# Output projection, residual, norms and small attentions per tile of 128 tokens, between the chunks of the running cross attention

**Profiler page.** One profiled execution on the slowest core, in us unless ns is written; L12 is line 12 of the kernel. 1 busy time (PEld: TensorE's weight loads), 2 busy tenths in 40 slices (PEclk: granted clock), 3 DMA queues, 4 the chain that ended last, 5 costly groups with the idle time before them and its releaser, 6 DMA issues.

```text
span 739.1 us, 13450 instructions
## 1 busy us (share of the span) xinstructions
PE 617.7 (84%) x5565; PEld 392.2 (53%) x5565; DVE 535.8 (72%) x817; ACT 410.7 (56%) x503; POOL 78.7 (11%) x84
## 2 busy tenths in 40 slices
PE   3596899899697638798999999999999999346997
PEld 3242566576475433265666666665656676223332
DVE  4566978873435756689898888989898752465997
ACT  1353788786102404465767777676767882512553
POOL 2706700000000000000000000000000000820121
PEclk9798999999868658899999999999999999755999
DMA  9304200001400000000000000000000004400000
GB/s 230 49 1 120 73 1 3 1 2 35 110 3 0 1 0 0 0 2 2 1 2 1 2 2 1 2 2 1 2 1 2 2 2 126 131 1 0 2 0 15
DMA packets 25686, 17.21 MB, mean 23 GB/s; under 512 B 14084, under 2 KB 23556, under 8 KB 25604
## 3 DMA queue, kind: packets, MB, share of 16 engines
q1 hardware_dynamic: 25621, 16.30, 8.6%
HBM read 16.02 MB, written 0.26 MB: 22 GB/s over the span
## 4 chain that ended last, share of the span: by engine, by line
PE 59%; DVE 27%; issue 5%; ACT 4%; POOL 2%; DMA 1%; SPq 0%; DVEq 0%; ACTq 0%
DVE Pl L505 6%; PE PS L336 6%; PE PS L337 6%; PE PS L338 6%; PE PS L312 6%; PE PS L351 5%; PE PS L355 4%; PE PS L353 4%; PE PS L806 4%; PE PS L390 3%; DVE mx L513 3%; DVE Qh L518 2%; PE PS L326 2%; DVE rows L691 2%; DVE Ql L1293 1%
## 5 line engine op out<-in xcount | busy, mean ns | idle before, releaser
L505 DVE TENSOR_TENSOR Pl<-pool,Ph 128x1024 f16<-128x1024 f32 (+1 forms) x136 | 167.5, 1232 | 33.8 <-ACT Ph L463 33.1
L513 DVE TENSOR_REDUCE mx<-PS 128x1 f32<-128x401 f32 (+1 forms) x272 | 152.8, 580 | 39.4 <-PE PS L312 36.2
L454 ACT ACTIVATE pool<-PS 128x1024 f32<-128x1024 f32 (+1 forms) x136 | 139.0, 1022 | 65.6 <-PE PS L338 63.7
L463 ACT ACTIVATE Ph<-pool 128x1024 f16<-128x1024 f32 (+1 forms) x136 | 143.7, 1056 | 44.0 <-PE PS L355 42.9
L351 PE MATMUL PS<-ctxNh,Ph 128*128 128x97 f16 (+1 forms) x1088 | 157.1, 206 | 8.4 <-DVE pool L549 5.9
L355 PE MATMUL PS<-ctxNh,Pl 128*128 128x97 f16 (+1 forms) x1088 | 156.8, 207 | 0.0
L353 PE MATMUL PS<-ctxNl,Ph 128*128 128x96 f16 (+1 forms) x1088 | 156.4, 205 | 0.0
L351 PEld LDWEIGHTS PS<-ctxNh,Ph 128*128 128x128 f16 (+1 forms) x1088 | 105.8, 97 | 28.5 <-ACT Ph L463 10.5
L353 PEld LDWEIGHTS PS<-ctxNl,Ph 128*128 128x128 f16 (+1 forms) x1088 | 105.6, 97 | 12.9
L336 PE MATMUL PS<-Qh,ctxTh 104*128 104x512 f16 (+3 forms) x272 | 105.7, 389 | 2.8 <-DVE Qh L518 2.8
L355 PEld LDWEIGHTS PS<-ctxNh,Pl 128*128 128x128 f16 (+1 forms) x1088 | 105.6, 97 | 0.0
(11 more groups left out here) (247 smaller groups left out, 821.7 us busy)
## 6 DMA issues: line engine op xcount, KB each, us to landing
pool<-in_ctx_dram SPq DMA_DIRECT2D x8, 432.0 KB, 3.7
ctxTh<-in_L_ffn_w_dram SPq DMA_DIRECT2D x12, 256.0 KB, 5.4
pool<-in_ctx_dram SPq DMA_DIRECT2D x8, 144.0 KB
pool<-in_L_xattn_Wq_dram SPq DMA_DIRECT2D x2, 512.0 KB, 4.5
pool<-in_L_xattn_Wo_dram SPq DMA_DIRECT2D x2, 512.0 KB, 9.3
ctxTl<-in_L_ffn_w_dram SPq DMA_DIRECT2D x4, 256.0 KB, 6.0
pool<-in_L_xattn_Wkv_dram SPq DMA_DIRECT2D x2, 384.0 KB, 8.7
ch<-in_ch_dram SPq DMA_DIRECT2D x1, 552.0 KB, 7.8
```

The costliest lines, as they stand in the source:

```text
L454: nc.scalar.activation(P32[0:n, at], PS[0:n, at], ACT.Exp).then_inc(t.sem("exp"), 1)
L463: nc.scalar.activation(Ph[0:n, at], P32[0:n, at], ACT.Copy).then_inc(t.sem("p_high"), 1)
L505: nc.vector.tensor_tensor(Pl[0:n, at], P32[0:n, at], Ph[0:n, at], ALU.subtract).then_inc(t.sem("p_low"), 1)
L513: nc.vector.tensor_reduce(mx[:, b % 2, k:k + 1], o[:, 0:t.slices[k % t.ns][1]], X, ALU.max)\
```

**Timings so far.**

| what | value |
|---|---|
| median of 3 runs | 741.57 us |
| the profiled execution, own time | 740.95 us |
| its span | 739.1 us |
| PE (TensorE matmul) busy | 617.7 us, 84% |
| DVE (VectorE) busy | 535.8 us, 72% |
| ACT (ScalarE) busy | 410.7 us, 56% |
| POOL (GpSimd) busy | 78.7 us, 11% |
| chain that ended last | PE 59%, DVE 27%, issue 5%, ACT 4%, POOL 2% |

**Computes.**

```python
def reference(x, ctx, mask, ...):
    x = x + L0_xattn(layernorm(x), ctx, ..., mask)   # q @ k.T, softmax, @ v, then out @ Wo + bo
    x = x + L0_attn(layernorm(x), ...)               # linear attention
    x = x + L0_ffn(layernorm(x), ...)                # act_qdq: one scale = max|x| over all tokens
    x = x + L1_xattn(layernorm(x), ctx, ...)
    x = x + L1_attn(layernorm(x), ...)
    x = x + L1_ffn(layernorm(x), ...)

def L0_attn(x, qkv_weight, proj_weight, proj_bias):
    qkv = relu(einsum('bnc,oc->bno', x, qkv_weight)).reshape(B, N, 3, H, D)
    q, k, v = qkv[:, :, 0], qkv[:, :, 1], qkv[:, :, 2]
    v_pad = concatenate([v, ones], axis=-1)
    vk = einsum('bnhe,bnhd->bhed', v_pad, k)
    vk_q = einsum('bhed,bnhd->bnhe', vk, q)
    return (vk_q[..., :D] / (vk_q[..., D:] + EPS)).reshape(B, N, C) @ proj_weight.T + proj_bias

def L1_attn(x, Wqk, bqk, gamma, beta, Wv, bv, rel_emb):
    qk = swish(x @ Wqk + bqk)
    q, k = qk * gamma[0] + beta[0], qk * gamma[1] + beta[1]
    v = swish(x @ Wv + bv)
    # sim = q k^T / S + relative bias, causal mask, attn = (1 + erf((sim - mu) / (std sqrt 2))) / 2
    ...

def L1_ffn(x, router_w, router_b, w1, b1, w2, b2, ow1, ob1, ow2, ob2):
    eid = argmax(softmax(x @ router_w + router_b))   # the router
    # rank of each token in its expert by a running count over all tokens, capacity 160
    ...
```

**Change tried.** The output projection, the residual, the norms and the small attention of a layer are handled per tile of 128 tokens (two sequences), as further events of the attention. A table, CHAIN, lists the events of a tile and how many steps after the tile's second sequence each one stands; those of the last tile, and those that find no step, follow the loop. The projection now has the attention rows as the stationary operand, so that its result lies with tokens on partitions and needs no transpose; the output biases enter as a product with a row of ones. In layer 1 the swish and the erf of the first three tiles are on GpSimd, those of the last on VectorE. The split of the experts is divided among four places of the last tile's chain. The loads of the layer-0 weights and of layer 1's Wv and Wo come earlier, during the loop; those of Wq and Wk of layer 1 after a norm of the last tile.

```diff
-        On = pool32[:, 3072:3072 + HEADS * TOK].rearrange("p (b h s) -> p b h s", b=B, h=HEADS)
+        On = pool32[:, 3072:3072 + 2 * ROWS].rearrange("p (h b s) -> p h b s", b=2, h=HEADS)
...
+        CHAIN = [[(0, "ho", 0), (0, "ho", 1), (1, "rows_a", 0), (1, "yT", 0), (2, "qkv", 0), (3, "kv", 0), (3, "kv", 1), (4, "nd", 0),
+                  (5, "proj", 0), (6, "rows_b", 0)],
+                 [(0, "ho", 0), (1, "ho", 1), (2, "rows_a", 0), (3, "yT", 0), (4, "qv", 0), (5, "silu", 0), (6, "sim", 0),
+                  (7, "erf", 0), (11, "av", 0), (13, "rows_b", 0), (14, "yT", 1), (15, "rlog", 0)]]
+        ZN = 21
+        UNBANKED = ("rows_a", "rows_b", "silu", "erf")
+        ON_DVE = ("ho", "kv", "nd", "proj", "rows_a", "rows_b", "sim", "av", "rlog", "bias")
+        ON_ACT = ("yT", "qkv", "qv", "erf", "sT")
...
+                if self.layer == 0:
+                    self.events[2 * n + 4].append(("sT", 0, 0))
+                else:
+                    self.events[2].append(("bias", 0, 0))
+                chain = CHAIN[self.layer]
+                spilled = []
+                for k in range(TILES - 1):
+                    for at, what, i in chain:
+                        g = (2 * k + 2) * n + 3 + at
+                        (self.events[g] if g < B * n else spilled).append((what, k, i))
+                last = [(what, TILES - 1, i) for _, what, i in chain]
+                self.after = [("rows", B - 1, half) for half in range(2)] + spilled[:1] + last[:2] + spilled[1:] + last[2:]
+                every = [("shift", 0, 0)] + [e for at in self.events for e in at] + self.after
+                self.place = {e: k for k, e in enumerate(e for e in every if e[0] not in UNBANKED)}
+                summed = [e for e in every if e[0] in ("proj", "av") or e[0] == "ho" and e[2]]
+                self.ln = {(e[1], int(e[0] != "ho")): 3 + 9 * self.layer + k for k, e in enumerate(summed)}
...
+        def pe_tile(pe, t, e, o):
+            what, k, i = e
+            c = slice(k * P, (k + 1) * P)
+            if what == "ho":
+                if i == 0:
+                    if t.layer == 0 and k == 0:
+                        pe.wait_ge(sem("small"), 16 * 4)
+                    bo = R_BO1 if t.layer else R_BO0
+                    nc.tensor.matmul(o[:, 0:D], ones1, rows1[:, bo:bo + D], start=True, stop=False)
+                    for half in range(2):
+                        pe.wait_ge(*t.free(("rows", 2 * k + 1, half)))
+                for h in range(8 * i, 8 * i + 8):
+                    ins = nc.tensor.matmul(o[:, 0:D], On[0:CD, h, :, :].rearrange("p b s -> p (b s)"), Bh[0:CD, h, :],
+                                           start=(h == 8), stop=(h % 8 == 7))
+            elif what == "yT":
+                pe.wait_ge(sem("ln_rows"), t.ln[k, i])
+                ins = nc.tensor.transpose(o[:, 0:P], yn[:, k, :], ident)
+            elif what == "sT":
+                pe.wait_ge(sem("mid"), 16 * 2)
+                for g in range(4):
+                    ins = nc.tensor.transpose(o[:, g * P:(g + 1) * P], sraw[:, g, :], ident)
+            elif what == "qkv":
+                pe.wait_ge(*t.free(("sT", 0, 0)))
+                pe.wait_ge(*t.free(("yT", k, 0)))
+                nc.tensor.matmul(o[:, 0:P], qkvT[:, 0:D], yT[:, c], start=True, stop=True)
+                ins = nc.tensor.matmul(o[:, P:P + 2 * D], yT[:, c], qkvT[:, D:3 * D], start=True, stop=True)
+            elif what == "kv":
+                pe.wait_ge(*t.free(("qkv", k, 0)))
+                r = slice(S * i, S * i + S)
+                nc.tensor.matmul(o[:, 0:P], kvrow[r, 0:D], kvrow[r, D:2 * D], start=True, stop=True)
+                ins = nc.tensor.matmul(o[:, P:P + 1], kvrow[r, 0:D], cf[r, C_ONE:C_ONE + 1], start=True, stop=True)
+            elif what == "nd":
+                for odd in range(2):
+                    pe.wait_ge(*t.free(("kv", k, odd)))
+                for at, m in ((0, kvm), (P, ksm)):
+                    for odd in range(2):
+                        ins = nc.tensor.matmul(o[:, at:at + P], m[:, odd, :], seqq[:, odd, :], start=not odd, stop=bool(odd))
+            elif what == "proj":
+                pe.wait_ge(*t.free(("nd", k, 0)))
+                nc.tensor.matmul(o[:, 0:D], ones1, rows1[:, R_PROJ:R_PROJ + D], start=True, stop=False)
+                ins = nc.tensor.matmul(o[:, 0:D], rat, projT, start=False, stop=True)
+            elif what == "bias":
+                pe.wait_ge(sem("hank"), 16)
+                ins = nc.tensor.matmul(o[:, 0:S], cf[0:S, C_FLIP:C_FLIP + P], hank[:, :], start=True, stop=True)
+            elif what == "qv":
+                pe.wait_ge(*t.free(("yT", k, 0)))
+                nc.tensor.matmul(o[:, 0:P], wqk1[:, 0, :], yT[:, c], start=True, stop=True)
+                nc.tensor.matmul(o[:, P:2 * P], ones1, rows1[:, R_BV:R_BV + D], start=True, stop=False)
+                ins = nc.tensor.matmul(o[:, P:2 * P], yT[:, c], wqk1[:, 1, :], start=False, stop=True)
+            elif what == "sim":
+                pe.wait_ge(sem("silu"), 5 * k + 4)
+                ins = nc.tensor.matmul(o[:, 0:P], kT, qT, start=True, stop=True)
+            elif what == "av":
+                pe.wait_ge(sem("silu"), 5 * k + 5)
+                pe.wait_ge(sem("z"), ZN * k + ZN)
+                ins = nc.tensor.matmul(o[:, 0:D], attnT, vr, start=True, stop=True)
+            else:
+                pe.wait_ge(*t.free(("yT", k, 1)))
+                nc.tensor.matmul(o[:, 0:EXPERTS], ones1, rows1[:, R_RB:R_RB + EXPERTS], start=True, stop=False)
+                ins = nc.tensor.matmul(o[:, 0:EXPERTS], yT[:, c], rw[:, :], start=False, stop=True)
+            return ins
...
-            ready = [slice(0, B - 2), slice(B - 2, B)]
-            pe.wait_ge(*t.free(("rows", B - 2, 0)))
-            pe.wait_ge(*t.free(("rows", B - 2, 1)))
-            pe_heads_out(t, ready[0], range(HEADS))
-            for half in range(2):
-                pe_misc(pe, t, ("rows", B - 1, half))
-            for half in range(2):
-                pe.wait_ge(*t.free(("rows", B - 1, half)))
-            pe_heads_out(t, ready[1], range(HEADS)).then_inc(sem("heads_p"), 1)
+            for e in t.after:
+                if e[0] not in UNBANKED:
+                    pe_misc(pe, t, e)
+                if e == ("ho", TILES - 1, 1) and t.layer == 0:
+                    pe.wait_ge(sem("w1_wvo"), 32)
+                    pe_weights_T(pe, "w1", (0, 1), first=4)
+                if e == ("qkv", TILES - 1, 0):
+                    pe_ffn_weights_T(pe)
...
+        def act_tile(act, t, e):
+            what, k, i = e
+            c = slice(k * P, (k + 1) * P)
+            if what == "erf":
+                act.wait_ge(sem("z"), ZN * k + 1)
+                nc.scalar.activation(ze, z2, ACT.Exp, scale=-1.0).then_inc(sem("ze"), 1)
+                return
+            act.wait_ge(*t.written(e))
+            o = t.bank(e)
+            if what == "yT":
+                if i:
+                    nc.scalar.activation(yTh[:, c], o[:, 0:P], ACT.Copy)
+                ins = nc.scalar.activation(yT[:, c], o[:, 0:P], ACT.Copy)
+            elif what == "sT":
+                ins = nc.scalar.activation(la[:, 1280:1792], o, ACT.Copy)
+            elif what == "qkv":
+                if k == 0:
+                    act.wait_ge(sem("fills"), 5)
+                for odd in range(2):
+                    r = slice(S * odd, S * odd + S)
+                    nc.scalar.activation(seqq[:, odd, r], o[:, r], ACT.Relu)
+                ins = nc.scalar.activation(kvrow, o[:, P:P + 2 * D], ACT.Relu)
+            else:
+                nc.scalar.activation(lin, o[:, 0:P], ACT.Identity, bias=vcol[:, 2:3])
+                nc.scalar.activation(ex, o[:, 0:P], ACT.Tanh, bias=half_b[:, :], scale=0.5)
+                nc.scalar.activation(svc, o[:, P:2 * P], ACT.Copy)
+                ins = nc.scalar.activation(ev, o[:, P:2 * P], ACT.Tanh, scale=0.5)
+            ins.then_inc(t.free(e)[0], 1)
...
+        def dve_tile(dve, t, e):
+            what, k, i = e
+            if what in ("rows_a", "rows_b"):
+                last = what == "rows_b"
+                n = t.ln[k, int(last)]
+                dve.wait_ge(sem("ln_rstd"), n)
+                nc.vector.tensor_scalar(yn[:, k, :], xs[:, k, :], mv[:, k, 0:1], rstd[:, k:k + 1],
+                                        ALU.subtract, ALU.mult).then_inc(sem("ln_rows"), 1)
+                if last and t.layer == 0:
+                    dve.wait_ge(sem("ln_rows"), n)
+                    nc.vector.tensor_reduce(ymax[:, k:k + 1], yn[:, k, :], X, ALU.max, apply_absolute_value=True)\
+                        .then_inc(sem("ymax"), 1)
+                return
+            dve.wait_ge(*t.written(e))
+            o = t.bank(e)
+            done = t.free(e)[0]
+            if what in ("ho", "proj", "av"):
+                if i:
+                    dve.wait_ge(*t.free(("ho", k, 0)))
```

(191 more changed lines are left out.)

453 lines of the change are left out of this document (133 added, 320 removed).

**Outcome.** Run time went up by 7.6%.

The kernel with the change takes 798.02 us (median of 4 runs, 795.75 to 799.5) against 741.66 us before: 1.076 times the time, 95% interval 1.0725 to 1.0794. The forecast was 718 us, faster.

The account below looks back on a forecast made before the run. The prediction took TensorE to bound both attention loops. From 741.6 us it subtracted 55 us won in the serial stretches and added 32 us in the loops, giving about 718 us, 80% range 704 to 736 us.

Parts of the forecast that it names:

- the waits: In the loops: in-order TensorE sometimes waits for a copy, a GpSimd power or the erf on GpSimd, 3 us in all.
- the added matmuls: In the loops: three tiles per layer add projection and small products on TensorE, 17 us in layer 1, about 12 in layer 0.
- the time won behind the loops: Serial stretches behind both attentions keep only the last 128 tokens: 24 us less in layer 0, 31 us in layer 1.
- TensorE is the limit in the loops: Both attentions: TensorE busy 252.5 of 260 us in layer 1, so added work lengthens the loop by about its TensorE time.
- The small products: In the loops, per tile: an estimated 2 us of TensorE time beside 3.8 us of projection.
- Behind layer 0: Serial stretch from attention to first feed-forward matmul: 51.7 us before, estimated 28 us after, 24 us less.
- Behind layer 1: Serial stretch to first expert matmul: 59 us before, 28 us after with GpSimd's expert split still beside it, 31 us less.
- The way to the other side that the forecast named: In the loops: some 60 stalls of about 0.8 us, GpSimd slowing VectorE; near 50 us added, ending at 760; slower: 0.07.

**Why the prediction was wrong.**

The cause of the loss: the change moves serial work into loops in which TensorE was already busy 93% (layer 0) and 97% (layer 1) of the time. There its own matmuls cost 47.5 us, the waits that they bring for other engines another 36 us, and the records of the other matmuls grew by 14 us, at a granted clock of 0.94 and 0.95 where it had been 1.00. That is 98 us. Behind the loops 43.6 us were won. With 3 us more in the rest of the kernel this is the measured difference of 57.4 us (spans of 739.1 and 796.5 us).

The forecast was 718 us, 80 us too low. The terms of its sum that were off: the added matmuls by 18.5 us (29 forecast, 47.5 measured), the waits by 33 us (3 and 36), the growth of the other matmuls' records by 14 us (nothing forecast), the time won behind the loops by 11.4 us (55 and 43.6), and the rest of the kernel by 3 us.

Point by point:

- **That TensorE is the limit in the loops and added work lengthens them one for one was right.** With three quarters of the projection's products left out for the six tiles inside the loops (16 us of TensorE time by the records) the loops fell by 16.7 us, and with the large waits gone too the whole kernel fell by 16.8 us.
- **The size of that work was wrong: 29 us forecast, 47.5 us measured.** The projection was right, 3.8 us per tile. The small products were put at 2 us per tile and are 4.4 us in layer 0 (24.7 / 3 - 3.8) and 3.8 us in layer 1 (22.8 / 3 - 3.8). And layer 0 was put at 12 us, as if the third tile ran largely behind its loop, while most of its events stand inside.
- **The waits were the step that failed most: 3 us forecast, 36 us measured.** The forecast named a power and the erf on GpSimd but priced neither. The power on 64 columns takes 10.6 us. TensorE comes to the product that needs it 4.7, 6.5 and 8.9 us too early, and nothing behind that product may start, the attention's own matmuls included. With a multiplication in the power's place the kernel took 773.35 us, 25 us less. A row of the kernel before gave the hint: the same power on four columns took 1.0 us. In layer 0 TensorE waited 6.0 us for rows made in the same step.
- **The clock was left out of the sum.** By the records of the granted clock TensorE ran at half speed for 13.7 us of layer 0's loop and 27.3 us of layer 1's, the attention's matmuls with it; before the change there was none of it in either loop. With the power made cheap 3.4 us of the 27.3 us were left. In layer 0, with the events one step later, there were none of these stretches and the loop was 13.8 us shorter, though the waits removed were 6.0 us. By the rows 7.1 us of that are idle time, 4.6 us the records of the other matmuls, now all at the higher clock, and 2.1 us those of the tile events; 5.2 us came back behind the loop, and the whole kernel won only 3.1 us (794.95 us).
- **Behind layer 0 the forecast was right:** 24 us less expected, 23.5 us measured; from the last tile's projection on, 28 us expected and 28.1 us measured.
- **Behind layer 1 it was wrong: 31 us less expected, 20.1 us measured.** The stretch to the first expert matmul fell from 59.0 to 35.1 us where 28 us had been forecast, and TensorE then waits 3.6 us for the router, so that the third pass over expert weights comes 41.7 us after the last sequence in place of 61.8. The split of the experts on GpSimd was named as a reason for a long chain, but its price was not worked through. Beside GpSimd's subtractions of 2.1 us each, eight of the short VectorE instructions of the last tile's chain took 1.5 to 2.1 us, where the same ones took 0.2 to 0.4 us without them. With the split cut to 8 columns the third pass came after 30.3 us, 11.4 us sooner, and the kernel took 786.53 us; the first expert matmul came after 27.5 us, so the 28 us forecast with the split is what the chain takes without it. The Trainium skill, SBUF — State Buffer, section "SBUF: two separate sides", says that VectorE and GpSimd share a pair of ports, which VectorE needs in a two-port mode or with two inputs in SBUF, and that one of them holds it for a whole instruction while the other blocks fully. The trace agrees for the split, with a normalization of 2.14 us beside it and 0.38 us without. It does not agree for GpSimd's power of 10.6 us: VectorE's products with two inputs in SBUF kept their 1.22 us beside it.
- **The way to the other side that the forecast named was near the truth and was given too little weight.** It had in-order queues stalling at every event, some 60 times for 0.8 us, and GpSimd slowing VectorE in the loops, and ended at 760 us. The stalls were not spread evenly, though: three waits made 20 of the 36 us. And VectorE was not slowed there in a way that cost time: with the power replaced its busy time in layer 1's loop stayed at 196.2 us.

There is a deeper mistake in the sum. It counted the time that leaves the serial stretches against the time added to the loops, without asking what kind of time it was. Behind the loops TensorE lost 35.8 us of records, but it had only 41.8 us of idle time to win, and 34.1 us of that remained. The split of the experts makes 11.3 us of the rest, as the run with the small split shows (idle 26.2 to 14.9 us). The other 23 us are most likely there because a tile of 128 tokens passes through the same links as 512 do; no run isolates that. The records that left are smaller than the 47.5 us that came into the loops, and with the large waits gone the change still lost. With the power cheap, layer 0's events later and the split small, all three, the kernel took 757.3 us, 1.8% slower than before. It was level with the kernel before, 740.5 us, only when three quarters of the projection in the loops, which are needed, were left out as well.

**What to carry to other kernels.**

Work hidden under a loop must run on an engine that has room there. Split the serial stretch into the limiting engine's own work and its idle time: only the idle time can be won, and only as far as the shorter chain really removes it. In an in-order queue one slow producer anywhere in a side chain stops the main work too, so price the slowest single instruction of the side chain at its real size before placing its consumer, and leave it that many steps.

**What was not expected of the hardware.**

- GpSimd's power: 0.55 us on one column per partition, 1.02 us on four, and 10.59 us (once 11.53 us) on 64, while a multiplication on the same 64 columns takes 0.32 us (once 1.27 us). The Trainium skill, GPSIMD Engine Reference, section 3.1 "Elementwise — side-by-side cycle accounting", gives about 2.6 cycles per element for a two-input operation at 1.2 GHz; by that rate 64 columns would be an estimated 0.14 us beside the dispatch. The trace agrees with the rate for subtractions of two inputs, 0.71 us on 288 columns and 1.98 us on 864 (2.2 ns per column, 2.6 cycles at that clock), and the multiplication's 0.32 us leaves room for the dispatch. The power is far outside it, and the page has no figure for it.
- That power did not hold up VectorE: 13 of its products with two inputs in SBUF ran beside one and took 1.22 us, as elsewhere in the loop, while beside GpSimd's subtractions of 2.1 us short VectorE instructions of 0.2 to 0.4 us took 1.5 to 2.1 us.
- A wait of a few us in a loop costs more than itself: removing 17.8 us of waits on the power shortened the loop by 24.7 us, with the mean granted clock going from 0.95 to 0.99; the other 6.9 us are shorter records of the matmuls.
